# Pairwise feature products on one core: folds of one group, quarter matmuls for neighbouring stages, a second swap buffer, weights loaded at stage 12, sums spread out

### Which function is being tuned?

```python
# B, F, E = 512, 32, 64; P = F * (F - 1) // 2 = 496
e = jnp.stack([tbl_0[ids[:, 0]], ..., tbl_31[ids[:, 31]]], axis=1)      # B, F, E
row_idx, col_idx = np.triu_indices(F, k=1)
p, q = e[:, row_idx, :], e[:, col_idx, :]
z = jnp.einsum('bpe,fpe,bpf->bp', p, kernel, q)                        # kernel: E, P, E
h = jnp.concatenate([z, dense_ctx], axis=1)                            # B, 512
h = jnp.maximum(h @ W_top1 + b_top1, 0.0)                              # 512 x 512
h = jnp.maximum(h @ W_top2 + b_top2, 0.0)                              # 512 x 256
y = h @ W_top3                                                         # 256 x 1
```

### Which lines change?

- A fold of 1024 KB becomes two of 512 KB, each issued once its two blocks' products are there; a round is summed when both have landed.
- In a "next" block the 64x128 matmul becomes two of 64x64, each on a quarter of the array.
- `swapped` has two buffers, so that a swap waits for the rest block before the previous one; each swap has a semaphore of its own.
- The weights of the output layers are queued at the first block of stage 12, not after the last chunk.
- `plan()` limits the sums it places after a burst of four blocks to the share that remains, accounts for the copy that frees `z_ps`, and has three changed durations.

```diff
+WEIGHTS_AT = 12
-TURN_US, COPY_US = 0.6, 0.8
+TURN_US, COPY_US = 0.7, 0.8
-FOLD_US, FOLDED_US = 1.3, 6.0
+FOLD_US, FOLDED_US, FOLD_LATE_US = 1.25, 5.5, 1.5
...
     def fold():
         nonlocal pool
-        g, begin = folds.pop(0)
+        (g, part), begin = folds.pop(0)
         pool = max(pool, begin) + FOLD_US
-        ready[g] = folded[g] = pool + FOLDED_US
-        pool_steps.append(("fold", g))
+        pool_steps.append(("fold", (g, part)))
+        if part:
+            ready[g] = folded[g] = pool + FOLDED_US
...
-    def add_sums(hold=0):
-        while len(pending) > hold and ready.get(pending[0], NEVER) <= pe:
+            dve = copied = max(dve, pe) + BANK_US
+
+    def can_begin(g):
+
+        return max(ready.get(g, NEVER), copied + SIGNAL_US if g and last_of_bank(g - 1) else 0)
+
+    def add_sums(hold, count):
+        while len(pending) > hold and count and can_begin(pending[0]) <= pe:
             add_sum()
+            count -= 1
...
             if block[n].J in turned:
-                add_sums(max(0, len(pending) - 1))
+                add_sums(max(0, len(pending) - 1), 1)
...
-                add_sums()
+
+                add_sums(0, -(-(len(all_rounds) - len(summed)) * BURST_BLOCKS // (len(block) - n - 1)))
...
-        swapped = sb("swapped", [P, B])
+        swapped = sb("swapped", [P, 2, B])
...
-                if i:
-                    sp.wait_ge(u_ready, rests[i - 1] + 1)
-                sp.dma_start(swapped[0:E, :], factor[E:P, b, :]).then_inc(swapped_in, 16)
-                sp.dma_start(swapped[E:P, :], factor[0:E, a, :]).then_inc(swapped_in, 16)
+                if i >= 2:
+                    sp.wait_ge(u_ready, rests[i - 2] + 1)
+                sp.dma_start(swapped[0:E, i % 2, :], factor[E:P, b, :]).then_inc(swapped_in[i], 16)
+                sp.dma_start(swapped[E:P, i % 2, :], factor[0:E, a, :]).then_inc(swapped_in[i], 16)
...
+            moves.append((first_with(WEIGHTS_AT), "weights", 0))
             moves.sort()
...
-            sp.dma_start(w1_sb[:, :, :], w1).then_inc(weights_in, 16)
-            sp.dma_start(w2_sb[:, :, :], w2).then_inc(weights_in, 16)
-            sp.dma_start(w3_sb[:, :], w3).then_inc(weights_in, 16)
-            sp.dma_start(b1_sb[:, :], b1).then_inc(weights_in, 16)
-            sp.dma_start(b2_sb[:, :], b2).then_inc(weights_in, 16)
...
-                    r = all_rounds[n]
-                    pool.wait_ge(prod_ready, r.blocks[-1] + 1)
-                    pool.dma_start(prod[:, r.slot % SLOTS, :, :], prod[:, r.other % SLOTS, :, :],
-                                   accum_op=ALU.add).then_inc(folded[n], 16)
+                    g, part = n
+                    r = all_rounds[g]
+                    pool.wait_ge(prod_ready, r.blocks[2 * part + 1] + 1)
+                    pool.dma_start(prod[:, r.slot % SLOTS, 2 * part:2 * part + 2, :],
+                                   prod[:, r.other % SLOTS, 2 * part:2 * part + 2, :],
+                                   accum_op=ALU.add).then_inc(folded[g], 16)
...
                     elif kind == "next":
-                        pe.matmul(u[:, 0, :], k[0:E, :], factor[0:E, J, :], start=True, stop=True)
+                        pe.matmul(u[0:E, 0, :], k[0:E, 0:E], factor[0:E, J, :], start=True, stop=True)
+                        pe.matmul(u[E:P, 0, :], k[0:E, E:P], factor[0:E, J, :], start=True, stop=True)
                         pe.matmul(u[0:E, 1, :], k[E:P, 0:E], factor[E:P, m, :], start=True, stop=True)
                         last = pe.matmul(u[E:P, 1, :], k[E:P, E:P], factor[E:P, J, :], start=True, stop=True)
```

More of the change, by code:

```diff
@@ L255, in plan @@
     landed = {J: FIRST_HOT_US for J in HOT_STAGES}
-    turned, pe_turned, product, ready, folded, summed = {}, {}, {}, {}, {}, []
+    turned, pe_turned, product, ready, folded, summed, copied = {}, {}, {}, {}, {}, [], 0
     act_queue, batches, done, quarter, folds = [], 0, {}, 0, []
@@ L323, in add_sum @@
     def add_sum():
-        nonlocal pe, dve
+        nonlocal pe, dve, copied
         g = pending.pop(0)
@@ L328, in add_sum @@
         steps.append(("sum", g))
-        pe = max(pe, ready[g]) + SUM_US
+        pe = max(pe, can_begin(g)) + SUM_US
         summed.append(g)
@@ L332, in add_sum @@
             steps.append(("bank", all_rounds[g].bank))
-            dve = max(dve, pe) + BANK_US
-    def add_sums(hold=0):
-        while len(pending) > hold and ready.get(pending[0], NEVER) <= pe:
+            dve = copied = max(dve, pe) + BANK_US
[3 more added lines that the diff above has]
+        while len(pending) > hold and count and can_begin(pending[0]) <= pe:
             add_sum()
+            count -= 1
     def slot_free(n):
+        nonlocal pe
         if n not in round_at:
@@ L348, in slot_free @@
         if what == "sum":
+            if g not in summed:
+                pe += 2 * SWITCH_US
             while g not in summed:
@@ L361, in plan @@
                 lookup()
-            while len(pending) > 1 and max(pe, ready.get(pending[0], NEVER)) + SUM_US <= landed[todo[0]]:
+            while len(pending) > 1 and max(pe, can_begin(pending[0])) + SUM_US <= landed[todo[0]]:
                 add_sum()
@@ L378, in plan @@
             batches += 1
-        elif n == all_rounds[round_at[n]].blocks[-1]:
+        else:
             g = round_at[n]
[L381 to L385, removed]
+            if all_rounds[g].folded and block[n].half:
+                folds.append(((g, all_rounds[g].blocks.index(n) // 2), product[n] + FOLD_LATE_US))
+            if n == all_rounds[g].blocks[-1]:
+                fresh.append(g)
+                if not all_rounds[g].folded:
+                    ready[g] = product[n]
         burst += 1
@@ L389, in plan @@
             turn_landed()
-            if pending and ready.get(pending[0], NEVER) <= pe:
+            if pending and can_begin(pending[0]) <= pe:
                 pe += SWITCH_US
-                add_sums()
+                add_sums(0, -(-(len(all_rounds) - len(summed)) * BURST_BLOCKS // (len(block) - n - 1)))
                 turn_landed()
@@ L479, in build @@
         hot_rows_in = sem("hot_rows_in")
-        swapped_in = sem("swapped_in")
+        swapped_in = [sem(f"swapped_in{i}") for i in range(len(RESTS))]
         split_in = [sem(f"split_in{i}") for i in range(len(FOLD_QUADS))]
@@ L541, in wait_slot @@
                 else:
-                    eng.wait_ge(folded[g], 16)
+                    eng.wait_ge(folded[g], 2 * 16)
         def wait_front(eng, i):
@@ L602, in split_quad, with load_weights @@
                                      factor[first:first + E // 2, (a, b)[j // 2], :]).then_inc(split_in[i], 16)
+            def load_weights():
+                sp.dma_start(w1_sb[:, :, :], w1).then_inc(weights_in, 16)
+                sp.dma_start(w2_sb[:, :, :], w2).then_inc(weights_in, 16)
+                sp.dma_start(w3_sb[:, :], w3).then_inc(weights_in, 16)
+                sp.dma_start(b1_sb[:, :], b1).then_inc(weights_in, 16)
+                sp.dma_start(b2_sb[:, :], b2).then_inc(weights_in, 16)
             sp.dma_start(ids_sb[:, :, :], ids).then_inc(ids_in, 16)
@@ L621, in _ @@
                         swap_fields(i)
+                    elif what == "split":
+                        split_quad(i)
                     else:
-                        split_quad(i)
+                        load_weights()
                 if c < chunks:
@@ L806, in _ @@
                     elif kind == "rest":
-                        pe.wait_ge(swapped_in, 2 * 16 * (rests.index(n) + 1))
+                        i = rests.index(n)
+                        pe.wait_ge(swapped_in[i], 2 * 16)
                         a, b = RESTS[J][1]
-                        pe.matmul(u[0:E, 0, :], k[0:E, 0:E], swapped[0:E, :], start=True, stop=True)
-                        pe.matmul(u[E:P, 0, :], k[E:P, E:P], swapped[E:P, :], start=True, stop=True)
+                        pe.matmul(u[0:E, 0, :], k[0:E, 0:E], swapped[0:E, i % 2, :], start=True, stop=True)
+                        pe.matmul(u[E:P, 0, :], k[E:P, E:P], swapped[E:P, i % 2, :], start=True, stop=True)
                         pe.matmul(u[0:E, 1, :], k[E:P, 0:E], factor[E:P, b, :], start=True, stop=True)
@@ L839, in _ @@
                     if r.folded:
-                        pe.wait_ge(folded[n], 16)
+                        pe.wait_ge(folded[n], 2 * 16)
                     else:
```

### Where does the old version spend its time?

The page is one execution under the profiler, slowest core; times in us unless marked ns, Lnnn a source line. Parts: engine busy times, 40 slices in busy tenths (PEclk is TensorE's granted clock), DMA queues, the critical chain, the costliest instruction groups (busy, mean ns, idle before and its releaser), DMA issues.

```text
span 239.4 us, 4038 instructions
## 1 busy us (share of the span) xinstructions
PE 219.4 (92%) x1148; PEld 88.5 (37%) x1148; DVE 165.4 (69%) x176; ACT 138.4 (58%) x1049; POOL 115.5 (48%) x122
## 2 busy tenths in 40 slices
PE   8899989999999999998889999998999982299995
PEld 3333333344424343424334443443342410043441
DVE  0899578677696988997958979999799970200100
ACT  0030010089984969583979699989999890000132
POOL 4777777777777772787657567711011110000000
PEclk9999999999999999999999999999999995579999
DMA  5894117231474641899999698989867999300000
GB/s 172 236 313 153 22 27 204 64 125 24 121 211 121 192 126 37 170 266 219 237 260 219 216 199 199 250 163 202 175 131 152 203 185 234 114 3 0 0 0 0
DMA packets 13161, 35.59 MB, mean 149 GB/s; under 512 B 4050, under 2 KB 4310, under 8 KB 11220
## 3 DMA queue, kind: packets, MB, share of 16 engines
q0 software_dynamic: 5344, 18.10, 37.1%
q1 hardware_dynamic: 6440, 15.58, 20.7%
q10 hardware_dynamic: 1356, 1.67, 2.5%
HBM read 16.45 MB, written 0.00 MB: 69 GB/s over the span
## 4 chain that ended last, share of the span: by engine, by line
PE 62%; DMA 16%; POOL 7%; issue 7%; DVE 4%; SPq 3%; ACT 1%; DVEq 0%
PE u_ps L818 19%; PE z_ps L848 10%; PE u_ps L773 9%; PE u_ps L571 7%; PE u_ps L804 7%; DMA gathered<-in_tbl,ids_sb 7%; POOL gathered L650 5%; DMA prod<-prod 4%; DMA b_sb<-in_b 3%; DVE prod L749 3%; PE t_ps L784 2%; PE u_ps L861 2%; DMA early<-in_hot_ids 2%; PE u_ps L814 2%; POOL prod L657 2%
## 5 line engine op out<-in xcount | busy, mean ns | idle before, releaser
L686 ACT ACTIVATE early<-early 128x64 f32<-128x64 f32 x512 | 122.5, 243 | 17.0 <-DVE early L749 15.2
L686 ACT ACTIVATION_READ_ACCUMULATOR early<-early 128x1 f32 x512 | 96.9, 189 | 0.0
L818 PE MATMUL u_ps<-factor,k_sb 64*128 64x512 f32 x160 | 79.9, 612 | 0.9 <-ACT factor L677 0.7
L819 PE MATMUL u_ps<-factor,k_sb 64*128 64x512 f32 x160 | 80.6, 616 | 0.0
L650 POOL DMA_INDIRECT gathered<-in_tbl,ids_sb x72 | 69.2, 961 | 21.9 <-issue 21.9
L749 DVE TENSOR_TENSOR prod<-u_ps,split 128x1024 f32<-128x1024 f32 x56 | 65.0, 1216 | 7.6 <-PE u_ps L819 7.6
L749 DVE TENSOR_TENSOR prod<-u_ps,factor 128x1024 f32<-128x1024 f32 x36 | 42.4, 1218 | 19.4 <-PE u_ps L816 9.1
L818 PEld LDWEIGHTS u_ps<-factor,k_sb 64*128 64x128 f32 x160 | 26.4, 185 | 45.4 <-issue 42.5
L749 DVE TENSOR_TENSOR early<-u_ps,quads 128x1024 f32<-128x1024 f32 x32 | 37.7, 1216 | 6.7 <-PE u_ps L804 6.7
L650 POOL DMA_INDIRECT quads<-in_tbl,ids_sb x32 | 33.0, 1032 | 12.0 <-issue 9.4
L657 POOL DMA_DIRECT2D prod<-prod x14 | 13.1, 937 | 44.2 <-DVE prod L749 44.0
(11 more groups left out here) (40 smaller groups left out, 110.4 us busy)
## 6 DMA issues: line engine op xcount, KB each, us to landing
prod<-prod POOLq DMA_DIRECT2D x14, 1024.0 KB, 9.2
k_sb<-in_kern SPq DMA_DIRECT2D x8, 768.0 KB, 7.5
split<-factor SPq DMA_DIRECT2D x48, 64.0 KB, 3.6
early<-in_hot_ids SPq DMA_DIRECT2D x6, 256.0 KB, 5.2
prod<-in_tbl ACTq DMA_DIRECT2D x6, 224.0 KB
gathered<-in_tbl,ids_sb POOLq DMA_INDIRECT x72, 4.5
swapped<-factor SPq DMA_DIRECT2D x8, 128.0 KB
w_sb<-in_w SPq DMA_DIRECT2D x1, 1024.0 KB, 10.8
```

The costliest lines, as they stand in the source:

```text
L686: last = act.activation(one, one, ACT.Copy, accum_out=batch_z[:, 2 * (w % 2) + t, z:z + 1])
L818: pe.matmul(u[:, 0, :], k[0:E, :], factor[0:E, J, :], start=True, stop=True)
L819: last = pe.matmul(u[:, 1, :], k[E:P, :], factor[E:P, J, :], start=True, stop=True)
```

### How fast was the old version?

| | before |
|---|---|
| median of 3 | 240.93 us |
| the profiled execution: its own time, its span | 241.18 us, 239.4 us |
| TensorE (PE) busy | 219.4 us (92%) |
| VectorE (DVE) busy | 165.4 us (69%) |
| ScalarE (ACT) busy | 138.4 us (58%) |
| GpSimd (POOL) busy | 115.5 us (48%) |
| mean of one block's product on VectorE (128x1024) | 1216 to 1218 ns |
| folds: count, size, median from issue to landing | 14, 1024 KB, 9.2 us |
| granted TensorE clock | 0.971 |

### What was expected?

It took VectorE and GpSimd's lookups to bound the second half, and transfers TensorE awaits the end. 10.0 + 1.9 + 1.7 + 2.5 + 1.0 - 2.0 = 15.1 us, from 240.9 to about 225.8 us, range 219.5 to 231.5.

### What happened to the run time?

The edit saved 8.9% of the run time.

The changed kernel takes 221.91 us (median of 4, 218.4 to 224.68) where the kernel before takes 242.1 us beside it (median of 4): the ratio is 0.911, 95% interval 0.890 to 0.933. The ratio leaves disturbed runs out (of the changed kernel it keeps 221.66 and 218.4 us), the medians do not. The change is faster by about 20 us.

A forecast was written before the change was run, and what follows sets the result against it.

The forecast's parts named there:

- its largest term: At the end, TensorE's waits for swapped fields (5.3 us) and for the output layers' weights (4.7 us) both go: 10.0 us.
- the terms for the middle of the kernel: Six neighbouring-stage blocks gain 2.5 us, spread sums 1 us; extra folds and early weights together cost 2 us.
- Both waits go: 10.0 us, and 1.9 us of slow matmuls: At the end, waits of 5.3 and 4.7 us vanish; first 16 output matmuls, 8.96 us against 7.06 later, gain 1.9 us.
- Quarter matmuls: 0.84 us for each of two blocks at the end (1.7 us), half of that for six others (2.5 us): Neighbouring-stage blocks, 2.06 us each, become bounded by VectorE's 1.22 us; lookups hide some of the six others' 5.0 us.
- Spread sums, 1 us: Spreading the sums takes out double bursts that starve VectorE: 1 us gained.
- I charge 2 us for the 14 extra folds on GpSimd and the early weights together: GpSimd's waits absorb much of the extra issues; weights' 1.5 MB share the DMA with lookups and folds: 2 us lost.
- the 11.5 us of issues: On GpSimd, nine of 14 extra folds fall before the last lookup, at about 1.28 us each: 11.5 us.
- The strongest way to the other side: Unabsorbed issues and weights delay each stage's fields, TensorE loses clock in new gaps: about 247 us; slower given 0.02.
- its own two prices: In the slower case, 11.5 us for the extra fold issues plus 7.5 us for the weights.

### Why was the prediction right?

The prediction said 225.8 us with a range of 219.5 to 231.5 and 0.93 for faster by over 2%; measured were 221.91 us. Its direction and its largest term held. That it came this near is in part luck: the terms for the middle of the kernel were off both ways, and the misses partly cancel.

The main cause: the wait of SyncE's queue for the only swap buffer. Before, the two last rest blocks stand close together, the second one's swap could be issued only after the first (192.64 us), and the weights were queued behind it (194.11 us). TensorE waited 5.3 us for the one and 4.7 us for the other, and ran at half clock for a while behind each. With the second buffer alone, added to the kernel before, these went out at 158.47 and 161.40 us, both waits were gone, and the kernel took 230.55 us beside 240.79: 10.2 of the 20 us. With one buffer put back in the changed kernel it took 228.49 us, 6.6 us more, though the weights had long landed.

The kernels can be set in a row, each with one part of the change more than the kernel in the row above it. In the trace of each, the time at which the last rest block but one begins (191.42 us before, 187.28 us after) divides the span: what is gained from there to the end of the first 16 output matmuls ("at the end") and before it ("ahead").

| added | median, us | forecast of its gain, us | gain in the span: at the end, ahead, us |
|---|---|---|---|
| (kernel before) | 240.65 to 242.1 beside these | | |
| second swap buffer | 230.55 | 10.0 + 1.9 | 13.0, -2.0 |
| quarter matmuls, spread sums, the new plan | 228.36 | 1.7 + 2.5 + 1.0 | 2.4, -0.4 |
| half folds | 222.87 | with the next, -2.0 | 0.0, 4.9 |
| weights at stage 12 (the changed kernel) | 221.91 | | 0.0, 1.7 |

The last column has one trace for each kernel, and another order of the parts would share the gain out otherwise; the -0.4 and the 1.7 us are within the spread of the runs. But for rounding it adds up to the 19.5 us between the spans of 239.4 and 219.9 us, where the forecast was 15.1.

Point by point:

- "Both waits go: 10.0 us, and 1.9 us of slow matmuls": right. The first 16 output matmuls fell from 8.96 to 7.11 us. The end gave 13.0 us, as the rest block between the waits had also run at half clock; 2.0 us of it were lost ahead, in a stretch where the weights now crossed a fold and a sum waited 2.7 us for it.
- "Quarter matmuls: 0.84 us for each of two blocks at the end (1.7 us), half of that for six others (2.5 us)": right in mechanism. With the 128-column matmul put back in the changed kernel it took 225.68 us, 3.8 us more, of which 2.35 us at the end and 1.5 us ahead in the trace. At the end a block's step is 0.86 us with four quarters and 2.06 us without, so there VectorE's 1.22 us a product, by which the forecast was limited, did not bound it. With whole folds and late weights the quarters and sums together gained nothing ahead of the end, so what the middle blocks give depends on the folds. The Trainium skill, page "TensorEngine Tiling (Array Packing)", section "Available Configurations", lists four tiles of 64x64, and its section "Key Properties" says that changing the tiling mode drains TensorE; the trace agrees, as the 64-column matmuls begin 1.06 us after the 128-column pair and not beside it.
- "Spread sums, 1 us": not measured by itself. Quarters, sums and the changed plan together, with whole folds and late weights, gave 230.55 - 228.36 = 2.2 us over the buffer alone, and 2.4 us of the span are the quarters at the end. A gain from the spread sums is not shown.
- "I charge 2 us for the 14 extra folds on GpSimd and the early weights together": this step failed, in its sign. The sum priced a half fold as one more issue of 1.28 us and gave nothing for what it does to the waits. That much of the 11.5 us of issues would be absorbed was right, about half of them: GpSimd carried 15.5 us more busy time, ten of the extra folds ahead of the last lookup, and that lookup went out 5.3 us later (159.6 and not 154.3 us). But by 170 us more products had been done all the same: VectorE had been busy 141.8 us, in the kernel before 137.3 us, and in the changed kernel with whole folds put back 133.6 us. Putting whole folds back cost 10.1 us with the early weights (231.99 us) and 5.5 us with the weights last (228.36 against 222.87 us).
- The early weights, the other half of that term: they cost 4.3 us on the kernel before with its whole folds (234.89 against 230.55 us), and nothing that can be measured with half folds (221.91 against 222.87 us). As a part of the change they were not needed: with the weights last, nothing waited for them.

So two misses stand against each other. The part ahead of the end was forecast at 3.5 us for quarters and sums, and gave nothing in this order; half folds and early weights were charged 2 us, and gave 6.6. The swap buffer came out 0.9 us under its 11.9.

The strongest way to the other side, fields arriving later and the clock lost in the gaps, was a real mechanism, and the half folds kept it small. Its 247 us cannot be added up from its own two prices: 15.1 us with the charge of 2 taken back, less 11.5 and 7.5 us, give 242.8, and the lost clock has no price. With whole folds beside the early weights a lookup landed 12.51 us after its issue, TensorE stood 4.9 us, VectorE 8.06 us, and the granted clock of 120 to 170 us was 0.93. Even so that kernel stayed 9 us ahead of the one before.

### What carries over to other kernels?

A queue that works in program order turns one wait into all the waits behind it. Look at what the last issues on it wait for: here one more small buffer took away two waits, and moving the later transfer forward was not needed. Where accumulating transfers share a queue with lookups, price a split by when its parts can start and what waits for them, not by the extra issues alone; and test a move of traffic on its own: here it cost 4.3 us beside whole folds and nothing that could be measured beside half ones.

### What did the runs show of the hardware?

- Lookups from HBM slow down beside other traffic: in the kernel with whole folds and early weights, the 8 lookups issued from 117.9 to 129.6 us landed 7.2 to 12.5 us after their issue (median 8.4). With whole folds and the weights last, the 9 of the same stretch landed in 4.4 to 7.7 us (median 5.6), and the 29 from 56 to 91 us, ahead of the folds, in 2.3 to 4.2 us (median 2.4). A whole fold issued there landed in 13.3 us beside the weights and in 8.4 us without them. The lookups and folds go over one queue, the weights over another. The Trainium skill, page "DMA: Bandwidth & Descriptors", section "Queues, rings and completion order", says that each DMA engine takes turns between the queues with work, a packet at a time; that a lookup is slower beside weights of another queue fits it, but no run here shows the turns themselves.
- A fold's time to landing is mostly not its size: half the bytes landed in 7.5 us and not 9.2 us (medians of the changed kernel and the kernel before), and from 131 to 160 us, where the DMA engines were busy, in 8.9 and 9.0 us.
- A wait of 4.03 us at the end (one swap buffer in the changed kernel) is followed by matmuls at half speed: a rest block whose two halves start 0.43 us apart in the changed kernel, at 2.4 GHz, starts them 0.88 us apart, with a granted clock of 0.50 (1.2 GHz) from 194 to 197 us.
